# Combined low-rank matrices for pairs of batches in a LoRA kernel bound by its transfers

### What does this kernel compute?

```python
# x [8, 512, 2048]; ids [8]; A [8, 2048, 16]; B [8, 16, 2048]; W [2048, 2048]
# down [8, 2048, 64]; up [8, 64, 2048]; keys [8, 128]; Wq [128, 2048]
Bx = einsum('bni,bri->bnr', x, B[ids])
c = einsum('bnr,bor->bno', Bx, A[ids])
base = einsum('bsi,oi->bso', c, W)
q = einsum('bi,ki->bk', c.mean(axis=1), Wq)
coeffs = softmax(einsum('bk,ek->be', q, keys) / sqrt(128))
h = einsum('bsi,eir->bser', c, down)
out = x + base + einsum('be,bser,ero->bso', coeffs, h, up)
```

### What does the change do?

M is made for groups of batches, (0,1), (2,3), (4,5), (6) and (7). The weights of `pick_m` and `delta` are 32 columns wide for a pair instead of 16, so that a quadrant holds the M rows of both batches. Bx of each batch gets 32 rows, of which the other batch's 16 are zero: the matrix that adds the quarters (`sum_sb`, now built on the chip from a narrower part of `head`) places the 16 rows in the upper or the lower half, by the batch's part. `updates` multiplies 32 rows. `xr` grows from two to four buffers, and `wat` takes the place of two of them. The load of x 1 moves in front of W's last part, and `up` behind it. The order on each engine is written out by hand: M of a pair stands behind both batches' `bx` and `scores`, and the first M wholly behind the last chunk of W.

```diff
+GROUPS = ((0, 1), (2, 3), (4, 5), (6,), (7,))
-        xr = sb("xr", [P, 2, S])
+        xr = sb("xr", [P, 4, S])
-        g_scaled = sb("g_scaled", [P, KE, R])
+        g_scaled = sb("g_scaled", [P, KE, 2 * R])
...
             load_whole_x(0)
             load_w(3)
             load_w(4)
-            load_up()
-            load_w(5)
             sp.wait_ge(b_picked, NB)
             load_whole_x(1)
+            load_w(5)
+            load_up()
             sp.wait_ge(w_used, 10)
...
-            def pick_m(b, first, end):
+            def pick_m(g, first, end):
+                b, n = GROUPS[g][0], len(GROUPS[g])
...
-                    mm = nc.tensor.matmul(m_ps[TILE * j:TILE * j + R, :], pick[:, b, :],
+                    mm = nc.tensor.matmul(m_ps[TILE * j:TILE * j + n * R, :],
+                                          pick[:, b:b + n, :].rearrange("p b r -> p (b r)"),
                                           p_sb[:, j * S:(j + 1) * S], start=first, stop=end)
...
-                    mm = nc.tensor.matmul(m_ps[TILE * j:TILE * j + R, :], g_scaled[:, k, :],
+                    mm = nc.tensor.matmul(m_ps[TILE * j:TILE * j + n * R, :], g_scaled[:, k, 0:n * R],
                                           up_sb[:, k, j * S:(j + 1) * S], start=first, stop=end)
...
-                        rows = slice(TILE * j, TILE * j + R)
+                        rows = slice(TILE * j, TILE * j + height)
...
-                                              m_sb[rows, b % 2, i * P:(i + 1) * P], xr[rows, b % 2, :],
+                                              m_sb[rows, g % 2, i * P:(i + 1) * P], xr[rows, b % 4, :],
...
             w_chunk(11)
+            w_chunk(12)
+            bx(1, 0)
+            bx(1, 1)
+            w_chunk(13)
+            bx(1, 2)
+            bx(1, 3)
+            w_chunk(14)
+            add_quarters(1)
+            scores(1)
+            w_chunk(15)
             pe.wait_ge(up_in, 16)
-            delta(0, 0, True, False)
-            w_chunk(12)
-            delta(0, 1, False, False)
-            w_chunk(13)
-            delta(0, 2, False, False)
-            w_chunk(14)
-            delta(0, 3, False, False)
-            w_chunk(15)
-            bx(1, 0)
+            for k in range(KE):
+                delta(0, k, k == 0, False)
             pick_m(0, False, True)
-            bx(1, 1)
...
+            updates(1, 3)
+            add_quarters(3)
+            scores(3)
+            m_of(1)
+
+            updates(2, 0)
...
-            nc.vector.memset(wat[:, :, :], 0.0).then_inc(wat_cleared, 1)
+            nc.gpsimd.memset(wat[:, :, :], 0.0).then_inc(wat_cleared, 1)
...
-    consts = np.zeros((P, P + E + R + 1), np.float32)
+    consts = np.zeros((P, CW + E + R + 1), np.float32)      # CW = 48
```

More of the change, by code:

```diff
@@ L12 @@
 TILE = 32
+GROUPS = ((0, 1), (2, 3), (4, 5), (6,), (7,))
+GROUP = {b: g for g, batches in enumerate(GROUPS) for b in batches}
+PART = {b: batches.index(b) for batches in GROUPS for b in batches}
 W_PARTS = ((0, 2), (2, 4), (4, 8), (8, 10), (10, 14), (14, 16))
@@ L31, in lora_ffn @@
     K = GW - ER
-    E = HW - AW - P - R - 1 - NB
+    E = HW - AW - (TILE + R) - R - 1 - NB
     LAST = NB - 1
@@ L63, in lora_ffn @@
         gt = sb("gt", [P, KE, NB * R])
-        wat = sb("wat", [P, NB, P])
+        wat = xr[:, 2:4, :].rearrange("p i s -> p (i s)").rearrange("p (b m) -> p b m", b=NB)
         pick = sb("pick", [P, NB, R])
-        g_scaled = sb("g_scaled", [P, KE, R])
[L67 to L70, removed]
+        g_scaled = sb("g_scaled", [P, KE, 2 * R])
+        CW = TILE + R
+        sum_in = head_sb[:, AW:AW + CW]
+        keys_sb = head_sb[:, AW + CW:AW + CW + E]
+        row_sb = head_sb[:, AW + CW + E:AW + CW + E + R]
+        adapter_sb = head_sb[:, AW + CW + E + R:AW + CW + E + R + 1]
+        sum_sb = sb("sum_sb", [P, 2, P // TILE, TILE])
         ids_i = head_sb[:, HW - NB:HW].bitcast(I32)
@@ L76, in lora_ffn @@
         sum_wide = sb("sum_wide", [P, P])
[L77 to L80, removed]
+        neg_max = sb("neg_max", [P, 2])
+        sexp = sb("sexp", [P, 2, E])
+        ssum = sb("ssum", [P, 2])
+        srec = sb("srec", [P, 2])
         b_all = xs[:, C * S:C * S + NA * C * R]
@@ L112, in lora_ffn @@
         ids_cast = sem("ids_cast")
+        sum_set = sem("sum_set")
         pick_set = sem("pick_set")
@@ L268, in add_quarters @@
                 pe.wait_ge(xq_done, b + 1)
-                nc.tensor.matmul(bx_ps[:, :], sum_sb, xq[:, :], start=True, stop=True).then_inc(x_mm, 1)
+                if b == 0:
+                    pe.wait_ge(sum_set, 2)
+                nc.tensor.matmul(bx_ps[:, :], sum_sb[:, PART[b], :, :].rearrange("p n m -> p (n m)"), xq[:, :],
+                                 start=True, stop=True).then_inc(x_mm, 1)
             def scores(b):
                 pe.wait_ge(wide_done, b + 1)
-                if b > 0:
-                    pe.wait_ge(m_copied, b)
-                nc.tensor.matmul(m_ps[:, 0:E], sum_wide[:, :], ka[:, b, :],
+                if GROUP[b] > 0 and PART[b] == 0:
+                    pe.wait_ge(m_copied, GROUP[b])
+                at = PART[b] * E
+                nc.tensor.matmul(m_ps[:, at:at + E], sum_wide[:, :], ka[:, b, :],
                                  start=True, stop=True).then_inc(scores_mm, 1)
-            def pick_m(b, first, end):
+            def pick_m(g, first, end):
+                b, n = GROUPS[g][0], len(GROUPS[g])
                 for j in range(OJ):
                     if first and j == 0:
-                        pe.wait_ge(exp_done, b + 1)
-                    if b == 0:
+                        pe.wait_ge(exp_done, b + n)
+                    if g == 0:
                         pe.wait_ge((p_act, p_dve)[j % 2], j // 2 + 1)
-                    mm = nc.tensor.matmul(m_ps[TILE * j:TILE * j + R, :], pick[:, b, :],
+                    mm = nc.tensor.matmul(m_ps[TILE * j:TILE * j + n * R, :],
+                                          pick[:, b:b + n, :].rearrange("p b r -> p (b r)"),
                                           p_sb[:, j * S:(j + 1) * S], start=first, stop=end)
@@ L287, in pick_m, with delta @@
                     mm.then_inc(m_mm, 1)
-            def delta(b, k, first, end):
+            def delta(g, k, first, end):
+                b, n = GROUPS[g][0], len(GROUPS[g])
                 if k == 0:
-                    pe.wait_ge(g_scaled_done, b * 2 + 2)
+                    pe.wait_ge(g_scaled_done, (b + n) * 2)
                 for j in range(OJ):
-                    mm = nc.tensor.matmul(m_ps[TILE * j:TILE * j + R, :], g_scaled[:, k, :],
+                    mm = nc.tensor.matmul(m_ps[TILE * j:TILE * j + n * R, :], g_scaled[:, k, 0:n * R],
                                           up_sb[:, k, j * S:(j + 1) * S], start=first, stop=end)
@@ L296, in delta, with m_of @@
                     mm.then_inc(m_mm, 1)
+            def m_of(g):
+                pick_m(g, True, False)
+                for k in range(KE):
+                    delta(g, k, False, k == KE - 1)
             def updates(b, i):
+                g = GROUP[b]
+                height = len(GROUPS[g]) * R
                 if i == 0:
-                    pe.wait_ge(m_copied, b + 1)
+                    pe.wait_ge(m_copied, g + 1)
                 for h in range(2):
@@ L335, in _ @@
             w_chunk(11)
-            pe.wait_ge(up_in, 16)
-            delta(0, 0, True, False)
-            w_chunk(12)
-            delta(0, 1, False, False)
-            w_chunk(13)
-            delta(0, 2, False, False)
-            w_chunk(14)
-            delta(0, 3, False, False)
-            w_chunk(15)
-            bx(1, 0)
-            pick_m(0, False, True)
-            bx(1, 1)
[L349 to L378, removed]
@@ new lines, in _ @@
+            w_chunk(12)
[8 more added lines that the diff above has]
+            w_chunk(15)
+            pe.wait_ge(up_in, 16)
+            for k in range(KE):
+                delta(0, k, k == 0, False)
+            pick_m(0, False, True)
+            updates(0, 0)
+            updates(0, 1)
+            bx(2, 0)
+            bx(2, 1)
+            updates(0, 2)
@@ new lines, in _ @@
+            bx(2, 2)
+            bx(2, 3)
+            updates(0, 3)
+            add_quarters(2)
+            updates(1, 0)
+            scores(2)
+            updates(1, 1)
+            updates(1, 2)
+            for q in range(XP):
+                bx(3, q)
+            updates(1, 3)
[3 more added lines that the diff above has]
+            updates(2, 0)
+            updates(2, 1)
+            bx(4, 0)
+            bx(4, 1)
+            updates(2, 2)
+            updates(2, 3)
@@ new lines, in _ @@
+            bx(4, 2)
+            bx(4, 3)
+            updates(3, 0)
+            add_quarters(4)
+            scores(4)
+            updates(3, 1)
+            bx(5, 0)
+            bx(5, 1)
+            updates(3, 2)
+            updates(3, 3)
+            bx(5, 2)
+            bx(5, 3)
+            add_quarters(5)
+            scores(5)
```

(149 more changed lines are left out.)

### What did one profiled run look like?

How to read it: one execution, slowest core, us unless ns; L and a number is a source line. 1 busy time by engine, 2 the same in 40 slices (tenths; PEclk the granted TensorE clock), 3 DMA queues, 4 the chain that set the end, 5 groups by cost and what they waited for, 6 DMA issues and landing times.

```text
span 227.6 us, 2477 instructions
## 1 busy us (share of the span) xinstructions
PE 206.2 (91%) x1088; PEld 74.1 (33%) x1088; DVE 85.0 (37%) x106; ACT 24.7 (11%) x62; POOL 3.0 (1%) x12
## 2 busy tenths in 40 slices
PE   7499999999999999999999999999799998987800
PEld 3155556443434333323232232322222312222200
DVE  2000010000000100148579484894942866554910
ACT  2000020000011000213120121202201300111000
POOL 0000040000000000000000000000000000000000
PEclk9889999999999999999999999999859999799555
DMA  6999999999999999999999999999999999999995
GB/s 221 433 428 441 409 475 420 420 418 464 409 449 400 441 446 403 443 443 441 415 412 420 432 435 428 423 432 429 432 432 419 438 429 429 449 420 449 412 426 245
DMA packets 5626, 95.65 MB, mean 420 GB/s; under 512 B 624, under 2 KB 624, under 8 KB 624
## 3 DMA queue, kind: packets, MB, share of 16 engines
q1 hardware_dynamic: 3456, 60.82, 62.8%
q10 hardware_dynamic: 2160, 34.69, 35.8%
HBM read 61.95 MB, written 33.55 MB: 420 GB/s over the span
## 4 chain that ended last, share of the span: by engine, by line
PE 63%; DMA 21%; DVE 11%; ACT 1%; issue 0%
PE y_ps L223 25%; DVE xs L478 10%; PE bx_ps L262 9%; DMA out_y<-xs 9%; DMA xs<-in_x 8%; PE m_ps L293 8%; PE y_ps L308 8%; PE y_ps L215 7%; DMA head_sb<-in_head 4%; PE m_ps L284 2%; PE y_ps L216 2%; PE bx_ps L269 1%; PE y_ps L244 1%; ACT m_sb L423 1%; DVE g_scaled L468 0%; PE y_ps L235 0%
## 5 line engine op out<-in xcount | busy, mean ns | idle before, releaser
L478 DVE TENSOR_TENSOR xs<-y_ps,xs 128x1024 f32<-128x1024 f32 x64 | 75.1, 1219 | 39.6 <-PE y_ps L308 39.4
L223 PE MATMUL y_ps<-xs,head_sb 128*128 128x512 f32 x128 | 57.5, 598 | 0.0
L308 PE MATMUL y_ps<-xr,m_sb 16*128 16x512 f32 x256 | 46.0, 680 | 2.4 <-ACT m_sb L423 1.4
L262 PE MATMUL bx_ps<-xs,b_sb 128*32 128x512 f32 x256 | 34.1, 635 | 1.6 <-DMA xs<-in_x 1.6
L223 PEld LDWEIGHTS y_ps<-xs,head_sb 128*128 128x128 f32 x128 | 23.5, 190 | 30.9 <-issue 30.9
L293 PE MATMUL m_ps<-up_sb,g_scaled 128*16 128x512 f32 x256 | 30.0, 602 | 0.2 <-DVE g_scaled L468 0.2
L308 PEld LDWEIGHTS y_ps<-xr,m_sb 16*128 16x128 f32 x256 | 14.6, 192 | 28.7 <-DVE xs L478 14.3
L215 PE MATMUL y_ps<-xs,head_sb 128*128 128x512 f32 x32 | 18.0, 647 | 2.9 <-DMA head_sb<-in_head 2.9
L458 DVE TENSOR_REDUCE neg_max<-m_ps 128x1 f32<-128x8 f32 x8 | 1.3, 159 | 40.5 <-PE m_ps L275 40.5
L262 PEld LDWEIGHTS bx_ps<-xs,b_sb 128*32 128x32 f32 x256 | 6.9, 113 | 24.5 <-issue 24.5
L293 PEld LDWEIGHTS m_ps<-up_sb,g_scaled 128*16 128x16 f32 x256 | 7.1, 99 | 22.2 <-issue 21.1
(11 more groups left out here) (34 smaller groups left out, 41.6 us busy)
## 6 DMA issues: line engine op xcount, KB each, us to landing
out_y<-xs ACTq DMA_DIRECT2D x12, 2048.0 KB, 20.1
xs<-in_x SPq DMA_DIRECT2D x4, 4096.0 KB, 24.9
xs<-in_x SPq DMA_DIRECT2D x8, 2048.0 KB, 18.6
xs<-in_w_main SPq DMA_DIRECT2D x4, 2048.0 KB, 26.2
xs<-in_w_main SPq DMA_DIRECT2D x2, 4096.0 KB, 19.9
out_y<-xs ACTq DMA_DIRECT2D x2, 4096.0 KB, 18.8
xs<-in_w_gq SPq DMA_DIRECT2D x4, 1280.0 KB, 12.5
up_sb<-in_up SPq DMA_DIRECT2D x1, 4096.0 KB, 29.8
```

The costliest lines, as they stand in the source:

```text
L223: mm = nc.tensor.matmul(y_ps[:, j * S:(j + 1) * S], a_sb[:, n, :], w_ring[:, at, j * S:(j + 1) * S], start=(n == 0), stop=(n == C - 1))
L262: mm = nc.tensor.matmul(bx_ps[at:at + TILE, :], b_sb[:, b, c * R:c * R + TILE], chunks(b, c), start=(c < 4), stop=(c >= C - 4))
L308: mm = nc.tensor.matmul(y_ps[:, bank * S:(bank + 1) * S], m_sb[rows, b % 2, i * P:(i + 1) * P], xr[rows, b % 2, :], start=True, stop=True)
L478: nc.vector.tensor_tensor(at, y_ps[:, pair:pair + 2 * S], at, ALU.add).then_inc(y_added, 1)
```

### How long did it take before?

| what | before |
|---|---|
| time, median of 3 runs | 229.33 us (229.28 to 229.77) |
| the profiled execution's own time | 229.4 us |
| its span in the profile | 227.6 us |
| TensorE busy | 206.2 us (91%) |
| VectorE busy | 85.0 us (37%) |
| ScalarE busy | 24.7 us (11%) |
| HBM read, written | 61.95 MB, 33.55 MB |
| mean rate of the transfers over the span | 420 GB/s |
| mean granted TensorE clock | 0.934 |

### What did the forecast say?

The prediction took the transfers, not TensorE, to bound the kernel: 229.33 us less 0.1 for fewer bytes and 0.1 to 0.2 for a closed hole gave 229.1 us, range 228.5 to 229.8 us.

### What happened to the run time?

The kernel now needs 1.2% more time.

| what | before | after |
|---|---|---|
| time, median of 4 runs | 229.31 us (228.81 to 229.77) | 234.31 us (232.04 to 236.57) |
| ratio of after to before | | 1.0122, 95% interval 1.0086 to 1.0158 |
| the profiled execution's own time | 229.4 us | 232.14 us |
| its span | 227.6 us | 230.3 us |
| TensorE busy | 206.2 us | 199.0 us |

The four runs of after lie in two pairs, near 232.1 and near 236.5 us; the ratio is worked out from the lower pair, the median lies between them. The diff above leaves out the end of TensorE's order, on which much hangs: before, Bx of the second half of batch 7, `bx(7, 2)` and `bx(7, 3)`, stood ahead of `updates(6, 3)`, now it stands behind.

A forecast was written before the change was run, and what follows sets the result against it.

The forecast's parts named there:

- The bytes and the limit by transfers: Whole kernel: 95.65 MB at 431 GB/s is 221.9 us of the 227.6 us span; bytes stay but for 0.04 MB.
- TensorE loses at least 11 us of work: On TensorE: three of eight M's go, each with 3.75 us of products with up; none on the path setting the end.
- The first store 3 us later, without harm: First M waits for Bx of two batches and all of W: store 3 us after 105.67 us; queue doesn't run dry.
- Stores are made faster than they drain, and the last ones should be ready well earlier: After the first store: last stores, issued at 212.40 us and 5 us later, come earlier, closing only a 0.2 us hole.
- The strongest way to slower: At a pair's M, waiting for both batches' x: queue dry for some 2 us, end at 231.3 us; slower's chance 0.10.

### Why was the prediction wrong?

The prediction said: no change, 229.1 us (228.5 to 229.8), because the transfers set the end and TensorE's work doesn't. (M is the combined matrix of a batch. For it all of the batch's x must be loaded and reduced to Bx and the scores; behind it come the updates, VectorE's adds and the stores.) The changed kernel took 232.1 us in the runs that the ratio of 1.0122 rests on, and 235 to 237 us in others.

- **The bytes and the limit by transfers: right.** 95.65 MB became 95.60, and the three traced runs that issued their last two stores from 212.4 to 214.4 us (the kernel before, the changed one with batch 7's order put back, the changed one with the pair of batches 4 and 5 split) stop at the same end, with spans of 227.6, 227.3 and 227.1 us. No run of any kernel here, however many M's it made, took less than 228.8 us.
- **TensorE loses at least 11 us of work: right for the products with up, worth nothing.** They fell from 30.0 to 18.1 us. The updates took part of it back, 53.3 us for 46.0, so that busy time fell by 7.2 us. Their width isn't the reason: eight update matmuls took 1.14 us with 16 rows and with 32. But 20 in a row took 5.65 us, at the pace of VectorE's adds (1.22 us for the result of four), and the rows count that as busy.
- **The first store 3 us later, without harm: right, though the delay wasn't there in every run.** It was issued at 105.95 us for 105.67 in the first trace, at 108.6 and 108.9 in two others, and the DMA share from 100 to 120 us was 1.00 in all three traces. The later first store cost nothing.
- **"Stores are made faster than they drain, and the last ones should be ready well earlier": this step failed.** The prediction put TensorE's work off the path that sets the end. But the first of the last two stores came 6.3 us later, at 218.68 instead of 212.40 us, and the transfers had nothing to move for 4.8 us. The trace of the kernel before already spoke against it: batch 5's store at 185.85 and batch 6's at 201.53 us are 15.7 us apart, and 4.2 MB at 431 GB/s drain in 9.7. The last load was issued by 174.2 us. Behind it only stores were added to the queue, and they were made more slowly than they drained. Counting what TensorE saves over the whole span hid that the tail is a chain: x in, Bx, sum, scores, M, updates, add, store, each waiting for the one before.
- **The strongest way to slower: half of what happened.** It named a queue that runs dry for some 2 us because a pair's M waits for both batches' x, and ends at 231.3 us; it had a chance of 0.10. The pair's wait was there and accounts for 3.6 of the 6.3 us or a little more. But the queue didn't run dry at the pair: it did so at 204 and at 216 us, ahead of the stores of batches 6 and 7, which are in no pair, for 4.8 us together, and the rest of the delay came from batch 7's order, which the prediction didn't name.

**The main cause** is that the chain of work ahead of the last two stores became 6.3 us longer, where the kernel before had only some 3.4 us to spare. Two things in the change lengthened it.

The first is the pair (4,5): its first updates start at 165.30 us, where batch 4's alone started at 155.36, because M waits for x 5, whose second half TensorE could read only from 153.94 us on. Where batch 6's updates start, 3.6 us of this are left (191.51 for 187.91). With that pair split and the tail left as changed they start at 187.23 us, the last stores came 4.3 us earlier and the traced run took 228.91 us.

The second is the order written for batch 7: Bx of its second half stands behind all of batch 6's updates, so that the last M is late. From batch 6's updates to batch 7's it took 2.7 us more (21.35 for 18.67). With the former order put back alone the changed kernel took 229.57 us (ratio to before 1.0041; six of ten runs below 229.7, four near 231.6), where unedited it had ratios of 1.0122 and 1.0309 in its two sets of runs, of which the second was on another chip and the first isn't known to have been on the same. Done alone in the kernel before, it cost 2.05 us on one and the same chip (231.34 for 229.29), at a lower clock than the kernel before showed there.

One relation holds all of it together. In all five traces in which batch 7's first store was issued later than 214.4 us the span ended 11.6 to 11.7 us behind that issue: 218.68 to 230.3, 221.76 to 233.4, 223.77 to 235.4, 223.99 to 235.6 and 217.55 to 229.2. In the three traces where that issue was at 214.4 us or earlier the transfers ended it at 227.1 to 227.6 us. The kernel before thus had about 3.4 us to spare (227.6 - 11.6 - 212.4 = 3.6; with 227.3 it is 3.3), the change took 6.3, and the difference is the 2.7 us by which the span grew. That is also why either repair alone sufficed in its traced run: each brought that issue forward by more than 2.7 us, by 4.5 and by 4.3.

The clock is in these times too. From 200 to 204 us the changed kernel ran at a granted clock of 0.50, the level of 1.2 GHz, and Bx of batch 7 took 3.64 us; with batch 7's order put back the stretch showed 1.00 and the same matmuls 1.92 us. The traced run of the changed kernel that took 235.2 us, and that with batch 6's store moved (237.3 us), also made the M of the pair (4,5) largely at 0.50: 5.06 and 5.35 us for the products with up, which took 3.62 us in the run of 232.1 us. In the run of 232.1 us TensorE waited 3.38 us for x 5 up to 153.94 us, and the granted clock was 0.79 from 152 to 156 us. The Trainium skill, "TensorE: Matmul & The Clock Gate", section "Loop structure matters more than you think", says that a long wait for a DMA between matmuls lets the clock fall; the trace agrees. The length of the wait alone doesn't tell how far it falls: with batch 6's store moved TensorE waited 1.95 us for the same load, up to 154.45 us, and the clock was 0.68, 0.50, 0.50 and 0.61 in the four windows from 152 to 168 us.

The clock can undo the repair. With batch 7's order put back and batch 6's M also made earlier, one run of 237.4 us was traced: Bx of batch 7 took 3.64 us between batch 6's updates too, the stretch from batch 6's updates to batch 7's took 22.70 us, and the last two stores were issued at 223.99 us. How much of the 2.0 to 2.7 us of batch 7's order is order and how much clock wasn't separated by a run.

What stays open: the split kernel took 228.9 us in two runs and 234.3 and 235.3 in two, and only one of 228.9 us was traced. That the split alone repairs the kernel is shown for that trace; it isn't shown that it does so every time. Nor is it shown what makes the clock fall in some executions of one kernel and not in others, though the changed kernel's runs of 232.1 us had a mean granted clock of 0.939 and 0.946 and those of 236.5 us 0.919 and 0.920.

### What carries over to other kernels?

In a kernel bound by its transfers, measure how long the last store has between its issue and the end, compare it with what that store needs by itself, and treat the difference as all that a reordering may spend: here 15.2 us against 11.6, a figure that only the later kernels' traces gave. Sharing work between two batches saves engine time, which such a kernel has in plenty, and pays with waiting for the second batch, which it doesn't. Once the loads have ended, put what the last batch's result depends on ahead of the previous batch's remaining work.

### What did the runs show of the hardware?

- The 16 matmuls of Bx of batch 7's second half took 1.92 us at a granted clock of 1.00 and 3.64 us at 0.50. In the five traces where they stand behind all of batch 6's updates they took 3.39 to 3.64 us; in the three where they stand between those updates, 1.92, 3.24 and 3.64 us. So the place goes along with the clock, but doesn't decide it.
- Busy time in the rows didn't tell the level of the clock: from 196 to 208 us TensorE counted as busy for 10.5 of 12 us at 0.50 (the kernel before with batch 7's order changed) and for 10.1 of 12 us at 1.00 (the changed kernel with it put back).
- Wider weights cost no time here: the 32 products with up of one M took 3.62 us with the 32 columns of a pair and 3.63 us with the 16 of one batch.
- The unedited changed kernel gave 232.1 or 236.5 us in one set of runs and 235.2 to 237.0 in another, where the kernel before stayed within 228.8 to 230.2 us in all but one of its 30 runs (231.0 us), though its mean granted clock lay anywhere from 0.923 to 0.944 in them. Its own trace shows the clock at 0.50 from 164 to 168 us and still ends at 227.6 us: its slack of some 3.4 us can take up such a fall, and the changed kernel had none left.
